# First head's value, query and key products moved into the mixture's last rows

## What was changed

The values of heads 0 and 1 and the queries and keys of head 0 are multiplied inside the mixture's block, tile by tile behind the turning of the last rows. For that the mixture names its PSUM banks by the attention's tensors, the turned rows use two banks instead of four, and the first head's queries and keys lie in three other banks than those of later heads. The three bias loads are issued with the mixture's first loads, and GpSimd scales the query's bias and the first head's query weights as the mixture begins.

```diff
-        bank = [pb(f"mbank{i}", [128, 512], F32) for i in range(8)]
+        bank = [k.score[:, 512 * i:512 * (i + 1)] for i in range(3)] + [k.turn[:, 512 * i:512 * (i + 1)] for i in range(3)] + [k.message[:, :], k.ff[:, :]]
-        nextnorm = NextNorm(sem, "a", bank[0:4])
+        nextnorm = NextNorm(sem, "a", bank[3:5])
...
                 D1.gpsimd(nc, pool)
+                pool.wait_ge(k.bias_in, 48)
+                pool.tensor_scalar(k.BQK[0:DK, :], k.BQK[0:DK, :], -SCALE, None, ALU.mult).then_inc(k.scaled, 1)
+                pool.wait_ge(k.wqk_in[0], 16)
+                pool.tensor_scalar(k.WQK[0][:, :, 0:DK], k.WQK[0][:, :, 0:DK], -SCALE, None, ALU.mult).then_inc(k.scaled, 1)
...
-                nextnorm.tensor(nc, k, pe)
+                def project_first(t):
+                    pe.wait_ge(nextnorm.taken, t + 1)
+                    if t == 0:
+                        pe.wait_ge(k.wv_in, 16)
+                        pe.wait_ge(k.scaled, 2)
+                    i = t // 4
+                    for c in range(DC):
+                        last = nc.tensor.matmul(bank[i][0:TP, 128 * (t % 4):128 * (t % 4 + 1)], k.XT[:, c, t * TP:(t + 1) * TP], k.WV[:, c, :],
+                                                start=c == 0, stop=c == DC - 1)
+                    if t in (3, 7, 9):
+                        last.then_inc(k.v_mm, 1)
+                        c0, w = SPANS[i]
+                        for c in range(DC):
+                            last = nc.tensor.matmul(bank[5 + i][:, 0:w], k.WQK[0][:, c, :], k.XT[:, c, c0:c0 + w], start=c == 0, stop=c == DC - 1)
+                        last.then_inc(k.proj_mm, 1)
+
+                nextnorm.tensor(nc, k, pe, project_first)
...
 def load_projections(sp, k, d):
+    sp.dma_start(k.BQK[:, :], d["qk_b"]).then_inc(k.bias_in, 16)
+    sp.dma_start(k.BV[:, :], d["v_b"].rearrange("(a n) -> a n", a=1).to_broadcast([TP, D])).then_inc(k.bias_in, 16)
+    sp.dma_start(k.BFF[:, :], d["ff_b"].rearrange("(a n) -> a n", a=1).to_broadcast([TP, D])).then_inc(k.bias_in, 16)
...
+        def projected(g, i, half, w):
+            bank = (turn[:, 1024:1536], message, ff)[i] if g == 0 else score[:, 512 * i:512 * (i + 1)]
+            return bank[half, 0:w]
...
                 pool.memset(KLOW[DOWN, :].bitcast(F32), 0.0).then_inc(zeroed_scaled, 1)
-                pool.wait_ge(bias_in, 48)
-                pool.wait_ge(zeroed_scaled, 1)
-                pool.tensor_scalar(BQK[UP, :], BQK[UP, :], -SCALE, None, ALU.mult).then_inc(zeroed_scaled, 1)
...
                     if t == 0:
                         pe.wait_ge(qk_high, 9 * g + 9)
                         pe.wait_ge(qk_low, 6 * g + 6)
+                        if g == 0:
+                            pe.wait_ge(zeroed_scaled, 1)
+                            pe.wait_ge(v_biased, 3)
...
-                    if g < HEADS:
+                    if 0 < g < HEADS:
                         if t == 0 and g % 2 == 0:
                             project_v(g // 2)
                         if t < 2:
                             project_qk(g, SHARES[t])
```

More of the change, by code:

```diff
@@ L31 @@
 HEADS, DK = 8, 64
+SCALE = 1.0 / float(np.sqrt(DK))
 H2 = 1024
@@ L1126, in attention_stage @@
     UNITS = HEADS * NT
-    SCALE = 1.0 / float(np.sqrt(DK))
     UP, DOWN = slice(0, DK), slice(DK, 2 * DK)
@@ L1139, in attention_stage @@
     with ctx:
-        BQK = sb("BQK", [128, HEADS], F32)
-        BV = sb("BV", [TP, D], F32)
-        BFF = sb("BFF", [TP, D], F32)
+        BQK, BV, BFF = k.BQK, k.BV, k.BFF
         Q = sb("Q", [128, N], F32R)
@@ L1157, in attention_stage @@
         DEN = sb("DEN", [TP, UNITS], F32)
[L1158 to L1162, removed]
+        score, turn, message, ff = k.score, k.turn, k.message, k.ff
+        zeroed_scaled = sem("zeroed_scaled")
         bff_added = sem("bff_added")
         wff_in, wff_high, wff_low = sem("wff_in"), sem("wff_high"), sem("wff_low")
-        v_mm, v_biased, v_high, v_low = sem("v_mm"), sem("v_biased"), sem("v_high"), sem("v_low")
-        proj_mm, qk_high, qk_low = sem("proj_mm"), sem("qk_high"), sem("qk_low")
+        v_mm, proj_mm = k.v_mm, k.proj_mm
+        v_biased, v_high, v_low = sem("v_biased"), sem("v_high"), sem("v_low")
+        qk_high, qk_low = sem("qk_high"), sem("qk_low")
         score_mm, masked, exped = sem("score_mm"), sem("masked"), sem("exped")
@@ L1190, in load_ff @@
                         sp.dma_start(WFF[half, :], d["ff_w"][DK * g:DK * (g + 1), :]).then_inc(wff_in, 16)
-                sp.dma_start(BQK[:, :], d["qk_b"]).then_inc(bias_in, 16)
-                sp.dma_start(BV[:, :], d["v_b"].rearrange("(a n) -> a n", a=1).to_broadcast([TP, D])).then_inc(bias_in, 16)
-                sp.dma_start(BFF[:, :], d["ff_b"].rearrange("(a n) -> a n", a=1).to_broadcast([TP, D])).then_inc(bias_in, 16)
                 load_ff(0)
@@ L1234, in _ @@
                 for g in range(HEADS):
[L1235 to L1239, removed]
+                    if g:
+                        pool.wait_ge(k.wqk_in[g % 2], 16 * (g // 2 + 1))
+                        pool.wait_ge(zeroed_scaled, g)
+                        if g == 1:
+                            pool.wait_ge(bff_added, NT)
+                        pool.tensor_scalar(k.WQK[g % 2][:, :, UP], k.WQK[g % 2][:, :, UP], -SCALE, None, ALU.mult).then_inc(zeroed_scaled, 1)
                     if g == 0:
+                        pool.wait_ge(zeroed_scaled, 1)
                         for t in range(NT):
@@ L1250, in _ @@
             def _(dve):
-                dve.wait_ge(bias_in, 48)
-                dve.wait_ge(zeroed_scaled, 2)
+                dve.wait_ge(k.bias_in, 48)
+                dve.wait_ge(k.scaled, 2)
                 def v_bias(j):
@@ L1265, in qk_rest @@
                         dve.wait_ge(qk_high, 9 * g + 3 * i + 3)
-                        nc.vector.scalar_tensor_tensor(out=Q[DOWN, c0:c0 + w], in0=score[UP, 512 * i:512 * i + w], scalar=BQK[UP, g:g + 1],
+                        nc.vector.scalar_tensor_tensor(out=Q[DOWN, c0:c0 + w], in0=projected(g, i, UP, w), scalar=BQK[UP, g:g + 1],
                                                        in1=Q[UP, c0:c0 + w], op0=ALU.add, op1=ALU.subtract).then_inc(qk_low, 1)
-                        nc.vector.scalar_tensor_tensor(out=KLOW[UP, c0:c0 + w], in0=score[DOWN, 512 * i:512 * i + w], scalar=BQK[DOWN, g:g + 1],
+                        nc.vector.scalar_tensor_tensor(out=KLOW[UP, c0:c0 + w], in0=projected(g, i, DOWN, w), scalar=BQK[DOWN, g:g + 1],
                                                        in1=KHIGH[DOWN, c0:c0 + w], op0=ALU.add, op1=ALU.subtract).then_inc(qk_low, 1)
@@ L1360, in _ @@
             def _(act):
-                act.wait_ge(bias_in, 48)
-                act.wait_ge(zeroed_scaled, 2)
+                act.wait_ge(k.bias_in, 48)
+                act.wait_ge(k.scaled, 2)
                 def qk_first(g, spans):
@@ L1367, in qk_first @@
                         act.wait_ge(proj_mm, 3 * g + i + 1)
-                        nc.scalar.activation(Q[UP, c0:c0 + w], score[UP, 512 * i:512 * i + w], ACT.Identity, bias=BQK[UP, g:g + 1]).then_inc(qk_high, 1)
+                        nc.scalar.activation(Q[UP, c0:c0 + w], projected(g, i, UP, w), ACT.Identity, bias=BQK[UP, g:g + 1]).then_inc(qk_high, 1)
                         for half in (DOWN, UP):
-                            nc.scalar.activation(KHIGH[half, c0:c0 + w], score[DOWN, 512 * i:512 * i + w], ACT.Identity,
+                            nc.scalar.activation(KHIGH[half, c0:c0 + w], projected(g, i, DOWN, w), ACT.Identity,
                                                  bias=BQK[DOWN, g:g + 1]).then_inc(qk_high, 1)
@@ L1444, in project_v @@
                     pe.wait_ge(k.wv_in, 16 * (j + 1))
-                    if j:
-                        pe.wait_ge(masked, 2 * NT * j)
+                    pe.wait_ge(masked, 2 * NT * j)
                     for t0, n in GROUPS:
@@ L1455, in project_qk @@
                 def project_qk(g, spans):
-                    pe.wait_ge(zeroed_scaled, g + 3)
-                    if g:
-                        pe.wait_ge(masked, NT * g)
+                    pe.wait_ge(zeroed_scaled, g + 1)
+                    pe.wait_ge(masked, NT * g)
                     for i in spans:
@@ L2140, in program @@
         k.wex_high, k.wex_low, k.scale_in, k.gate_in = (ctx.enter_context(nc.semaphore(n)) for n in ("wex_high", "wex_low", "f_scale_in", "f_gate_in"))
+        k.bias_in, k.scaled, k.v_mm, k.proj_mm = (ctx.enter_context(nc.semaphore(n)) for n in ("t_bias_in", "t_scaled", "t_v_mm", "t_proj_mm"))
         k.stats, k.moments, k.std = (ctx.enter_context(nc.semaphore(n)) for n in ("f_stats", "f_moments", "f_std"))
@@ L2170, in program @@
             k.WV = graph.enter_context(nc.sbuf_tensor("WV", [128, DC, 128], F32))
+            k.BQK = graph.enter_context(nc.sbuf_tensor("BQK", [128, HEADS], F32))
+            k.BV = graph.enter_context(nc.sbuf_tensor("BV", [TP, D], F32))
```

(3 more changed lines are left out.)

## The program it belongs to

```python
x = x + _L0_ffn_ref(_layernorm(x, axis=-1)[None], ...)[0]      # the mixture
x = x + _L1_gnn_ref(_layernorm(x, axis=-1), edge_index, ...)   # the attention

# _L1_gnn_ref
qkv = x @ W_qkv.T + b_qkv
Q, K, V = jnp.split(qkv, [DK * HEADS, 2 * DK * HEADS], axis=-1)   # 8 heads of 64
scores = jnp.einsum('ehd,ehd->eh', Q[receivers], K[senders]) / sqrt(64)
att = softmax of scores over the edges of each receiver
out = segment_sum(att[:, :, None] * V[senders], receivers)
return out.reshape(n_nodes, HEADS * DV) @ W_ff.T + b_ff
```

## Baseline

| | us |
|---|---|
| median of three runs (1626.99 to 1635.74) | 1633.6 |
| profiled execution, its own time | 1634.4 |
| its span | 1632.6 |
| PE busy | 1446.8 (89%) |
| DVE busy | 735.8 (45%) |
| ACT busy | 644.4 (39%) |
| POOL busy | 353.6 (22%) |
| mixture's last copy to `XT` ends | 629.45 |
| biases scaled on POOL | 637.27 to 637.53 |
| ACT's conversion of the 250-wide span (0.47 + 0.96) | 1.43 |
| DVE's conversion of the 250-wide span (0.47 + 0.48) | 0.95 |
| POOL idle before the mixture's first gather | 27.73 |

### Profiler output for the unedited kernel

One profiled execution on the slowest core, in us unless ns is written; L12 is line 12 of the kernel. 1 busy time (PEld: TensorE's weight loads), 2 busy tenths in 40 slices (PEclk: granted clock), 3 DMA queues, 4 the chain that ended last, 5 costly groups with the idle time before them and its releaser, 6 DMA issues. The chain is left out here.

```text
span 1632.6 us, 23066 instructions
## 1 busy us (share of the span) xinstructions
PE 1446.8 (89%) x7478; PEld 1086.1 (67%) x7479; DVE 735.8 (45%) x1438; ACT 644.4 (39%) x1118; POOL 353.6 (22%) x339
## 2 busy tenths in 40 slices
PE   5988799869999837899999999985999999989998
PEld 3565355636666625778788787875877788778833
DVE  6978540473000244765774775678531222223300
ACT  0123222534555423675775775764311222221100
POOL 0000000005222574011111111110022455653100
PEclk9999899958999967899999999997999999999999
DMA  3000695125666761143434343350143556554211
GB/s 95 0 0 0 270 409 222 40 95 186 207 218 198 212 175 52 26 58 51 58 58 64 39 64 46 45 148 28 51 124 92 182 183 217 194 177 112 57 32 31
DMA packets 114375, 184.39 MB, mean 113 GB/s; under 512 B 23264, under 2 KB 45792, under 8 KB 114305
## 3 DMA queue, kind: packets, MB, share of 16 engines
q0 software_dynamic: 39952, 72.72, 20.3%
q1 hardware_dynamic: 74333, 110.73, 19.6%
q10 hardware_dynamic: 20, 0.00, 0.0%
HBM read 95.01 MB, written 70.41 MB: 101 GB/s over the span
## 5 line engine op out<-in xcount | busy, mean ns | idle before, releaser
L1232 POOL DMA_DIRECT2D X<-OUTS x70 | 59.3, 848 | 365.4 <-ACT OUTS L1383 296.0
L1296 DVE TENSOR_TENSOR PTL<-turn,PTH 125x1000 fp32r<-125x1000 f32 (+1 forms) x160 | 121.9, 803 | 35.2 <-ACT PTH L1396 34.6
L275 PE MATMUL pA<-hot_src,hot_dst 125*125 125x500 bf16 (+1 forms) x576 | 112.9, 354 | 22.3 <-DVE hot_src L232 22.3
L1275 DVE CUSTOM_DVE_ANT_0 PROB<-score,NM 125x1250 f32<-125x1250 f32 x80 | 116.4, 1455 | 16.1 <-PE score L1478 16.0
L1396 ACT ACTIVATE PTH<-turn 125x1000 fp32r<-125x1000 f32 (+1 forms) x160 | 102.1, 691 | 52.5 <-PE turn L1513 52.2
L993 DVE SCALAR_TENSOR_TENSOR X<-RES,m_WEIGHT,X 125x512 f32<-125x512 f32 x40 | 30.0, 752 | 202.1 <-DMA RES<-m_rows_out,m_INDEX 202.0
L1101 PEld LDWEIGHTS mbank<-SLOTST,W 128*128 128x128 f32 x752 | 91.7, 195 | 41.8 <-issue 40.7
L1513 PE MATMUL turn<-IDENT,PROB 125*125 125x125 f32 x800 | 106.5, 282 | 9.2 <-DVE PTL L1296 8.8
L1375 ACT ACTIVATE PROB<-PROB,TOP 125x1250 f32<-125x1250 f32 x80 | 107.3, 1341 | 15.6 <-DVE TOP L1275 14.8
L275 PEld LDWEIGHTS pA<-hot_src,hot_dst 125*125 125x125 bf16 x576 | 72.6, 140 | 60.9 <-DVE hot_src L232 33.8
L1513 PEld LDWEIGHTS turn<-IDENT,PROB 125*125 125x125 f32 x800 | 99.0, 195 | 17.7 <-issue 17.0
(11 more groups left out here) (377 smaller groups left out, 2876.4 us busy)
## 6 DMA issues: line engine op xcount, KB each, us to landing
X<-OUTS POOLq DMA_DIRECT2D x70, 250.0 KB, 4.0
W<-w SPq DMA_DIRECT2D x32, 512.0 KB, 4.5
WRAW<-out_w POOLq DMA_DIRECT2D x16, 1024.0 KB, 7.4
f_rows_in<-BLANK SPq DMA_DIRECT2D x2, 7424.0 KB, 50.9
m_rows_out<-BLANK SPq DMA_DIRECT2D x1, 14080.0 KB, 38.0
SLOTS<-f_rows_in SPq DMA_DIRECT2D x50, 256.0 KB, 2.7
m_rows_out<-OUT SPq DMA_DIRECT2D x47, 256.0 KB, 3.5
f_rows_out<-BLANK SPq DMA_DIRECT2D x1, 6912.0 KB, 44.7
```

Source lines behind the costliest of these rows:

```text
L275: last = nc.tensor.matmul(blocks5(out), hot_dst[:, s * TP:(s + 1) * TP], five(hot_src[:, s * N + c0:s * N + c0 + w]), start=opening and s ...
L1275: nc.vector.tensor_tensor_reduce(out=five(PROB[u % 3][:, :]), in0=blocks5(score[0:TP, 0:1280]), in1=five(k.NM[:, u % NT, :]), scale=1.0, s ...
L1296: nc.vector.tensor_tensor(pt_tiles(PTL, u, t0, n), turn_tiles(t0, n), pt_tiles(k.PTH, u, t0, n), ALU.subtract).then_inc(prob_low, 1)
```

## Timing with the edit

New time over old: 0.9946, so faster.

The changed kernel took 1622.95 us (median of ten runs, 1620.45 to 1629.24), the kernel before, run beside it, 1633.66 us (1626.99 to 1638.37). The ratio is 0.9946 with a 95% interval of 0.9926 to 0.9967: 8.8 us less (1633.66 x 0.0054), between 5.4 and 12.1. The two medians differ by 10.7 us, which lies inside that interval.

What follows compares the result with a forecast made beforehand. Every step before the first scores was taken to wait for the one before; hiding about 20 us of products, partly given back, starts them 8.2 us earlier. 1633.6 - 8.2 is about 1625.4; predicted 1625.5 us, between 1619 and 1632.

Steps and rivals of the forecast that it cites:

- products in the gaps of the turning: At the mixture's end, value and query/key products fill TensorE's idle gaps of 1.14 us per tile; about 20 us leaves the chain.
- a part given back: Before the first scores: the mixture ends near 637.7 us instead of 629.5 and conversions follow it; 8.2 us remains won.
- the terms of the first scores' start: After the mixture's end near 637.7 us: stage change 0.3, ScalarE's conversions 5.5, VectorE's last pair 0.95; scores near 644.6 us.
- a clock rising at 616 instead of 619.6 us: During the interleaved turning, the clock rises by 616 us instead of near 619.6, after three tiles; the kernel would take 1623 us.
- TensorE becomes the limit of the turning: In the interleaved turning at 1.2 GHz, a tile costs TensorE 2.86 us, more than VectorE's cadence of 2.23 us.
- come out into the open: After the mixture's end, conversions that used to overlap the products follow: ScalarE's 5.5 us, then VectorE's last pair 0.95 us.
- the time at the 1.2 GHz level: In the interleaved turning, TensorE is busy from 611.2 us; the clock rises near 619.6 us, after three tiles.
- The rival, a clock that stays low through the stretch: Interleaved stretch at 1.2 GHz: query/key spans cost twice 8.56 us, kernel about 1643 us; called unlikely, slower given 0.06.
- Cost nothing: At the mixture's start, early bias loads and scaling fall into GpSimd's 27.7 us of idle time and cost nothing.
- the time saved before the first scores: First scores start near 644.6 us, 8.2 us earlier, and the whole kernel shortens equally: 1633.6 - 8.2, about 1625.4 us.

## Looking back

### Why the prediction was right

**The main cause.** The change acts between the first turned row (the first row tile that TensorE transposes at the mixture's end) and the attention's first scores; from the mixture's first GpSimd instruction to that row it took 272.77 us before and 272.78 us after. Between the last turned row and the first scores stood two things side by side: 20 us of products on TensorE, and a load and scaling of the biases that ended 7.8 us after the stage's start (629.72 to 637.53 us). The change takes both out of that stretch, and the first scores come 43.82 - 33.90 = 9.92 us earlier. Neither does it alone. With only the biases moved the kernel took 0.9986 of the time before (0.9967 to 1.0005); with only the products moved and the biases left late, 1.0001 (0.9985 to 1.0016), because then TensorE stood idle for 15.51 us until the conversions, which waited for the biases, were done. With the biases and the value products moved, and the query and key products left behind, it took 0.9943 (0.9920 to 0.9966), the gain of the whole change. With the biases and the query and key products moved, and the value products left behind, it took 0.9978 (0.9959 to 0.9998). So what is shown as the cause is products hidden between the turns, together with the biases that had lain beneath them. The value products are enough; once they are hidden, moving the query and key products too added nothing that these runs can tell from zero. The value products without the biases were not run.

**Forecast and measurement.** The forecast was 1625.5 us between 1619 and 1632 us, 8.2 us less than before; 1622.95 us was measured, and the ratio says 8.8 us less (5.4 to 12.1). The direction and the mechanism, products in the gaps of the turning with a part given back, were as forecast. A gain of over 0.5% got a chance of 0.48 and a time within 0.5% one of 0.46; the ratio 0.9946 lies just on the first side, and its interval holds both. Two of the sums are slightly off: the terms of the first scores' start (637.7 + 0.3 + 5.5 + 0.95) make 644.45 and not 644.6 us, and a clock rising at 616 instead of 619.6 us would save 1.8 us by the prediction's own terms, which gives 1623.6 and not 1623 us.

**The part given back.** The prediction said that TensorE becomes the limit of the turning and that the conversions, which ScalarE and VectorE had made beneath the products, come out into the open. Both are in the trace. TensorE was done 26.69 us after the first turned row (637.67 - 610.98), where the last turn before had ended after 19.83, and from there the first scores took 7.21 us, where 3.12 us had passed after the last product before; 6.9 were forecast. This is why 20 us of products bring only 9.9: 19.93 us of products and 0.94 us of waiting ahead of them leave the chain, and 6.86 and 4.09 us come back. The kernel with only the value products moved shows the exchange: its products in the mixture ended 5.1 us sooner, the query and key products then took 8.66 us with the conversions beneath them, and the first scores came 35.19 us after the first turned row, 1.3 us later than with the whole change. Those products had first waited 1.82 us, for a memset by the trace, which is of that size; no run takes that wait away.

**The clock.** The term that was mis-sized is the time at the 1.2 GHz level. The prediction let the clock rise 10.6 us after the first turned row; it rose about 6 us after it, while the second tile's values ran (they took 1.21 us, between 1.92 for the first tile and 1.04 for the third). Half of the 4.6 us between, 2.3 us, is an estimate of what this is worth, and the mixture's products ended 2.0 us earlier than forecast (26.69 against 28.7 us). Some of that is luck: in the kernel with only the value products moved, the instructions on TensorE are the same up to there, but the second tile's values still took 1.92 us and the clock rose about 8 us after the first turned row. The rival, a clock that stays low through the stretch, did not come about: the granted clock was 0.89 from the first turned row to the last product, and 0.50 over the turning before. The Trainium skill, "TensorE: Matmul & The Clock Gate", section "The HAM clock gate", says that the low clock is the default and that activity releases it; the trace agrees, since the same turns with idle time between them (10.68 of 20.70 us busy) stayed at 0.50.

**"Cost nothing".** The prediction put the early bias loads and scaling into GpSimd's idle time. POOL's timeline in the changed kernel:

```profile
338.20 0.16 POOL L853 MEMSET WHO<- 128x72 int32 x1 [162.73 <-POOLq L2190]
...
351.85 0.26 POOL L858 TENSOR_SCALAR BQK<-BQK 64x8 f32<-64x8 f32 x1 [11.27 <-DMA BFF<-ff_b]
352.51 0.95 POOL L860 TENSOR_SCALAR WQK<-WQK 128x256 f32<-128x256 f32 x1 [0.40 <-DMA WQK<-qk_w]
368.40 1.21 POOL L869 DMA_INDIRECT SLOTS<-m_rows,WHO  x1 [14.94 <-DVE TAIL L970]
```

GpSimd waits 11.27 us for the biases and still idles 14.94 us before its first gather, which starts 30.20 us after the stage's first instruction, as before (366.34 - 336.22 = 30.12). Right about the cost; but the prediction treated the move as an aside, and the runs show that without it the gain is zero.

**The rest of the kernel.** The prediction took the time saved before the first scores off the whole kernel, with nothing lost later. Nearly. Of the 9.92 us, 9.05 were left at the second head's first product. The 0.87 us went to one instruction, told of below. Behind that, single executions scatter by more than such a loss (975.5 to 980.2 us from the first scores to the end), so only the ratio speaks for the kernel as a whole.

### What to carry to other kernels

When a chain of work is hidden elsewhere, look for what had run beneath it: a load of 8 us that cost nothing under the old products becomes the new end of the chain, so both have to move together; here each alone measured as no change. Of several pieces that could be hidden, the ones that still have something running beneath them where they are may as well stay: here the query and key products, with the conversions beneath them. And an engine that runs in program order puts everything behind its first wait: the order of the conversions decides what can overlap, as the kernel with the value products left late shows, where VectorE's addition of the value bias stood first and all six of its conversions waited behind it (39.00 us to the first scores instead of 33.90).

### What the runs showed of the hardware

VectorE's subtraction that makes the low part of the output weights, a 128x512 tensor from two others, both in SBUF, took 0.69 us before:

```profile
658.76 0.69 DVE L1303 TENSOR_TENSOR WFFL<-WFF,WFFH 128x512 fp32r<-128x512 f32 x1 [2.02 <-ACT WFFH L1402]
```

In the changed kernel it fell into the stretch in which GpSimd adds a bias to `X`, ten additions that read SBUF:

```profile
639.52 12.31 POOL L1263 TENSOR_TENSOR X<-X,BFF 125x512 f32<-125x512 f32 x10
```

```profile
650.83 1.56 DVE L1324 TENSOR_TENSOR WFFL<-WFF,WFFH 128x512 fp32r<-128x512 f32 x1 [2.02 <-ACT WFFH L1423]
```

It took 1.56 us, 0.87 us more, and the third tile of scores started 8.94 us after the first instead of 8.07 (653.82 - 644.88 against 660.88 - 652.81). The other seven such subtractions of that execution kept 0.69 us, and so did, within 0.01 us, all eight in each of the five other kernels, where the additions had ended before the first of them. In the kernel with the products moved and the biases left late, they had ended only 0.6 us before it (642.37 + 12.29 = 654.66):

```profile
655.24 0.69 DVE L1324 TENSOR_TENSOR WFFL<-WFF,WFFH 128x512 fp32r<-128x512 f32 x1 [2.02 <-ACT WFFH L1423]
```

The Trainium skill, "SBUF — State Buffer", section "Who interferes with whom", says that a VectorE instruction with two SBUF inputs contends with a GpSimd instruction that reads SBUF. The trace agrees, with 0.87 us once; a kernel that moves only GpSimd's additions was not run, so the cause is argued from these traces and not shown by an experiment.

The clock fell back while TensorE waited for the conversions: the last product ended at 637.67 us, the granted clock was still 0.99 over 629.70 to 641.00 us and was 0.50 over 641 to 650 us, and the first scores ran at 0.62 us per 500 columns, as they had before. In the kernel with only the biases moved they ran at 0.39 us, although TensorE had been idle before them about as long as in the kernel before (3.08 and 3.12 us); so the length of that idle time alone does not settle the level at which they start.
